# Offset convolutions: how the second four-row tile is filled

### What is the reference?

```python
x = x + _L2_conv_ref(_gn(x), ...)   # snake branch
x = x + _L3_conv_ref(_gn(x), ...)   # deformable (dcn) branch

# L2: 18 channels out of 32, group norm, tanh
off = conv3x3(x, w_off, pad=1) + b_off
off = jnp.tanh(group_norm(off, gn_off_g, gn_off_b, groups=9))

# L3: 18 offset channels and 9 modulation channels out of 32
offsets = conv3x3(x, offset_w, pad=1) + offset_b
mod = jax.nn.sigmoid(conv3x3(x, mod_w, pad=1) + mod_b)
...
out = out * mod.mean(axis=1, keepdims=True) + bias
```

### Which lines change?

`low` is filled as before by four copies out of `xn`. `high` is made out of `low`: its upper half (partitions 0 to 63) is the lower half of `low` at the same i, one copy of 64 partitions; its lower half (64 to 127) is the upper half of `low` at i+1, one copy of 64 partitions x 31 rows, and its last row i = 31, which `low` does not hold, comes from `xn` by two copies of 32 partitions x 130 elements. For the first image of a stage ACT makes two copies of `low`; DVE makes the other two and all of `high`. For the others DVE makes all of `low` behind the units 0 to 3 and the upper half of `high` behind unit 5, and ACT the lower half of `high` behind unit 4. The hunks of `dcn_offsets` are those of `snake_offsets` over again, and are left out.

```diff
@@ -623,33 +623,51 @@
     NU = NI // UI
     BANKS = 4
 
-    OF_ACT = [((0, 0), 0), ((0, 1), 2), ((0, 2), 4)]
-    OF_DVE = [((0, 3), 0), ((1, 0), 1), ((1, 1), 2), ((1, 2), 3), ((1, 3), 4)]
+    LOW_AT = (0, 1, 2, 3)
+    UPPER_AT, LOWER_AT = 5, 4
 
     def __init__(self, s, xn, top, left, w):
         self.xn, self.top, self.left, self.w = xn, top, left, w
         self.rows = [[s.sb(f"{n}{i}", [P, self.NI, W + 2]) for i in range(2)] for n in ("low", "high")]
         self.acc = [s.ps(f"acc{i}") for i in range(self.BANKS)]
-        self.moved_act, self.moved_dve = s.sem("moved_act"), s.sem("moved_dve")
+        self.low_moved = [s.sem("low_moved_01"), s.sem("low_moved_23")]
+        self.upper_moved, self.lower_moved = s.sem("upper_moved"), s.sem("lower_moved")
         self.conv_done = s.sem("conv_done")
 
     def bank(self, b, u):
         return self.acc[(b * self.NU + u) % self.BANKS]
 
-    def move(self, eng, copy, moved, share, b, u=None):
-
-        for (high, q), after in share:
-            if u is not None and u != after:
-                continue
-            if b >= 2:
-                eng.wait_ge(self.conv_done, (b - 1) * self.NU)
-            r0 = self.top - 1 + 2 * high + q
-            copy(self.rows[high][b % 2][C * q:C * q + C, :, :],
-                 self.xn[C * b:C * b + C, r0:r0 + 4 * self.NI - 3:4, self.left - 1:self.left + W + 1]).then_inc(moved, 1)
+    def move_low(self, eng, copy, q, b):
+
+        if b >= 2:
+            eng.wait_ge(self.conv_done, (b - 1) * self.NU)
+        r0 = self.top - 1 + q
+        copy(self.rows[0][b % 2][C * q:C * q + C, :, :],
+             self.xn[C * b:C * b + C, r0:r0 + 4 * self.NI - 3:4, self.left - 1:self.left + W + 1]).then_inc(self.low_moved[q // 2], 1)
+
+    def move_upper(self, eng, copy, b):
+
+        eng.wait_ge(self.low_moved[1], 2 * b + 2)
+        if b >= 2:
+            eng.wait_ge(self.conv_done, (b - 1) * self.NU)
+        copy(self.rows[1][b % 2][0:2 * C, :, :], self.rows[0][b % 2][2 * C:P, :, :]).then_inc(self.upper_moved, 1)
+
+    def move_lower(self, eng, copy, b):
+
+        eng.wait_ge(self.low_moved[0], 2 * b + 2)
+        if b >= 2:
+            eng.wait_ge(self.conv_done, (b - 1) * self.NU)
+        last = self.NI - 1
+        for q in (2, 3):
+            copy(self.rows[1][b % 2][C * q:C * q + C, last, :],
+                 self.xn[C * b:C * b + C, self.top + 4 * last + 1 + q, self.left - 1:self.left + W + 1])
+        copy(self.rows[1][b % 2][2 * C:P, 0:last, :], self.rows[0][b % 2][0:2 * C, 1:self.NI, :]).then_inc(self.lower_moved, 1)
 
     def wait_moved(self, pe, b):
-        pe.wait_ge(self.moved_act, (b + 1) * len(self.OF_ACT))
-        pe.wait_ge(self.moved_dve, (b + 1) * len(self.OF_DVE))
+        for low in self.low_moved:
+            pe.wait_ge(low, 2 * b + 2)
+        pe.wait_ge(self.upper_moved, b + 1)
+        pe.wait_ge(self.lower_moved, b + 1)
 
     def convolve(self, pe, b, u):
         for dx in range(3):
@@ -1155,7 +1173,8 @@
                 x = raw[b % 2][:, half * (conv.NI // 2):(half + 1) * (conv.NI // 2), :]
                 act.activation(x, x, ACT.Tanh, bias=coef[:, b, 1:2], scale=coef[:, b, 0:1]).then_inc(tanh_ready, 1)
 
-            conv.move(act, act_copy(act), conv.moved_act, conv.OF_ACT, 0)
+            for q in (0, 1):
+                conv.move_low(act, act_copy(act), q, 0)
             for b in range(GI):
                 for u in range(NU):
                     v = b * NU + u
@@ -1166,8 +1185,8 @@
                                    ACT.Identity, bias=k.vec('L2_conv_b_off')).then_inc(raw_ready, 1)
                     if b > 0 and u in (2, 3, 5):
                         (root, lambda x: squash(x, 0), lambda x: squash(x, 1))[(2, 3, 5).index(u)](b - 1)
-                    if b + 1 < GI:
-                        conv.move(act, act_copy(act), conv.moved_act, conv.OF_ACT, b + 1, u)
+                    if b + 1 < GI and u == conv.LOWER_AT:
+                        conv.move_lower(act, act_copy(act), b + 1)
             root(GI - 1)
             squash(GI - 1, 0)
             squash(GI - 1, 1)
@@ -1202,7 +1221,10 @@
                 link(dve.tensor_tensor(d[:, c], gm[:, c], coef[:, b, 0:1], ALU.mult))
                 dve.tensor_tensor(coef[:, b, 1:2], k.vec('L2_conv_gn_off_b'), d[:, c], ALU.subtract).then_inc(coef_ready, 1)
 
-            conv.move(dve, dve.tensor_copy, conv.moved_dve, conv.OF_DVE, 0)
+            for q in (2, 3):
+                conv.move_low(dve, dve.tensor_copy, q, 0)
+            conv.move_upper(dve, dve.tensor_copy, 0)
+            conv.move_lower(dve, dve.tensor_copy, 0)
             for b in range(GI):
                 for u in range(NU):
                     v = b * NU + u
@@ -1210,8 +1232,10 @@
                         (spread, coefficients)[u - 1](b - 1)
                     dve.wait_ge(raw_ready, v + 1)
                     dve.bn_stats(st[b % 2][:, u, :], raw[b % 2][:, u * conv.UI:(u + 1) * conv.UI, :].rearrange("p i w -> p (i w)")).then_inc(stats_done, 1)
-                    if b + 1 < GI:
-                        conv.move(dve, dve.tensor_copy, conv.moved_dve, conv.OF_DVE, b + 1, u)
+                    if b + 1 < GI and u in conv.LOW_AT:
+                        conv.move_low(dve, dve.tensor_copy, conv.LOW_AT.index(u), b + 1)
+                    if b + 1 < GI and u == conv.UPPER_AT:
+                        conv.move_upper(dve, dve.tensor_copy, b + 1)
                 aggregate(b)
             spread(GI - 1)
             coefficients(GI - 1)
...
```

### What does the profiler show before the change?

One profiled execution on the slowest core, in us unless ns is written; L12 is line 12 of the kernel. 1 busy time (PEld: TensorE's weight loads), 2 busy tenths in 40 slices (PEclk: granted clock), 3 DMA queues, 4 the chain that ended last, 5 costly groups with the idle time before them and its releaser, 6 DMA issues. The chain is left out here.

```text
span 3253.9 us, 86811 instructions
## 1 busy us (share of the span) xinstructions
PE 2535.6 (78%) x38693; PEld 1524.4 (47%) x38693; DVE 2033.3 (62%) x2903; ACT 1766.8 (54%) x1863; POOL 1152.9 (35%) x804
## 2 busy tenths in 40 slices
PE   1775894657999907599999917499997195999998
PEld 0675332215777702155555512177775032555555
DVE  5996565835555457367777666355554663777775
ACT  1111454754555538367667747355554483777765
POOL 0221000005555316544444310155552184444442
PEclk7877897778999958799999968799998596999999
DMA  2455733120111181222222250101112621222221
GB/s 63 117 155 127 120 52 154 54 27 19 35 25 31 26 316 31 51 77 83 83 84 88 75 215 8 29 22 32 29 29 87 247 50 50 84 87 81 83 83 62
DMA packets 244230, 257.77 MB, mean 79 GB/s; under 512 B 79572, under 2 KB 174344, under 8 KB 243848
## 3 DMA queue, kind: packets, MB, share of 16 engines
q1 hardware_dynamic: 234632, 218.58, 24.7%
q0 software_dynamic: 9216, 33.56, 2.5%
HBM read 153.52 MB, written 98.57 MB: 77 GB/s over the span
## 5 line engine op out<-in xcount | busy, mean ns | idle before, releaser
L2191 PE MATMUL dense_spread<-dense_cp,kept_spread_yx 32*128 32x512 f32 x2432 | 479.2, 665 | 67.1 <-DVE dense_cp L2350 59.8
L1461 ACT ACTIVATE snake_samp<-snake_s 128x1024 f32<-128x1024 f32 x320 | 321.2, 1023 | 299.6 <-PE snake_s L1391 299.2
L2370 DVE TENSOR_TENSOR dense_hat<-dense_spread,dense_hat 128x1024 f32<-128x1024 f32 x256 | 301.6, 1220 | 248.5 <-PE dense_spread L2191 248.5
L1524 DVE TENSOR_SCALAR snake_hat<-snake_spread 128x1024 f32<-128x1024 f32 x256 | 301.5, 1219 | 205.0 <-PE snake_spread L1369 205.0
L2295 ACT ACTIVATE dense_hat<-dense_spread 128x1024 f32<-128x1024 f32 x256 | 248.8, 1022 | 284.0 <-PE dense_spread L2191 277.9
L1391 PE MATMUL snake_s<-snake_hat,snake_xt 64*64 64x128 f32 x10240 | 337.6, 274 | 19.2 <-ACT snake_samp L1461 18.8
L2315 ACT ACTIVATE dense_samp<-dense_s 128x864 f32<-128x864 f32 (+1 forms) x384 | 299.2, 834 | 78.7 <-PE dense_s L2241 78.5
L2241 PEld LDWEIGHTS dense_s<-dense_hat,dense_xt 64*64 64x64 f32 x11264 | 267.9, 134 | 145.4 <-issue 95.5
L1391 PEld LDWEIGHTS snake_s<-snake_hat,snake_xt 64*64 64x64 f32 x10240 | 285.0, 133 | 85.8 <-issue 42.2
L657 PE MATMUL dcnoff_acc<-dcnoff_low,kept_w_off 128*64 128x512 f32 x384 | 174.8, 610 | 182.4 <-DVE dcnoff_high L647 178.4
L2241 PE MATMUL dense_s<-dense_hat,dense_xt 64*64 64x108 f32 x11264 | 308.9, 257 | 0.5
(11 more groups left out here) (325 smaller groups left out, 4809.0 us busy)
## 6 DMA issues: line engine op xcount, KB each, us to landing
dense_cp<-offs SPq DMA_DIRECT2D x576, 56.0 KB
x<-blur_x SPq DMA_DIRECT2D x16, 1024.0 KB, 5.1
pre<-snake_ob SPq DMA_DIRECT2D x32, 512.0 KB, 3.8
dense_xr<-x SPq DMA_DIRECT2D x64, 256.0 KB, 3.2
out<-dense_xr SPq DMA_DIRECT2D x64, 256.0 KB, 2.6
gateconv_low<-x SPq DMA_DIRECT2D x24, 512.0 KB, 9.3
dense_cp<-offs SPq DMA_DIRECT2D x256, 48.0 KB
offs<-dcnoff_cm SPq DMA_DIRECT2D x64, 144.0 KB
```

The source lines that it names most:

```text
L1461: act.activation(samp[u % 2][:, :, i * MS:(i + 1) * MS, :, :].rearrange("p b m t h -> p b (m t h)"), sample_at(u, i)[:, :, :], ACT.Copy).t ...
L1524: ins = dve.tensor_scalar(strided(hat[u % 2][:, 0:1], GUARD + (4 * tau + 2 * half) * SW * SR, [[8, 2], [SW * SR, 2], [SR, SW], [1, 8]]), s ...
L2191: return pe.matmul(bank[:, :], k.spread_yx[r, kind, :], cp[u % 2][r, tile, :], start=True, stop=True)
L2370: dve.tensor_tensor(h, p_hat[pair][:, :, :].rearrange("p t (r x) -> p (t r) x", x=W), h, ALU.mult).then_inc(main_ready, 1)
```

### How long did it take before?

| | before |
|---|---|
| median of 3 runs | 3254.23 us (3253.47 to 3257.26) |
| profiled execution: time, span | 3256.03 us, 3253.9 us |
| granted TensorE clock, mean | 0.883 |
| busy: PE, DVE, ACT, POOL | 78%, 62%, 54%, 35% |
| L657 PE matmuls of `snakeoff_low` (384) | 181.2 us busy, 139.4 idle before, until DVE `snakeoff_high` |
| L657 PE matmuls of `dcnoff_low` (384) | 174.8 us busy, 182.4 idle before, until DVE `dcnoff_high` (178.4) |

### Faster or slower?

About level: a run takes 0.25% less time than it did.

| | before | changed |
|---|---|---|
| median of 10 runs | 3255.32 us (3251.6 to 3258.51) | 3247.69 us (3245.39 to 3249.6) |
| ratio to before, 95% interval | | 0.9975 (0.9966 to 0.9985) |
| profiled execution: time, span | 3256.03, 3253.9 us | 3248.47, 3246.5 us |
| busy ACT, DVE, PE | 1766.8, 2033.3, 2535.6 us | 1669.0, 2024.7, 2531.8 us |

The kernel became 7.6 us faster, half of what was forecast, although ACT lost 98 us of work.

The account below looks back on a forecast made before the run. The prediction took the four stages to run one after another, with TensorE waiting on copies, so every saving reaches the end: 6 us at starts, 6 in dcn, 3 in snake, 15 in all, giving 3239 us, range 3231 to 3247.

Parts of the forecast that it names:

- The start of a stage: First image of each snake and dcn offsets stage: TensorE starts at about 10.3 instead of 11.8 us; 6 us in all.
- The premise: First image's copies: a copy costs by elements, not by partitions, so VectorE's last copies take some 2.6 us more.
- strongest counter-case: A 64-partition copy costs twice a 32-partition one; stages start 2.5 us later, about 3270 us; slower was given 0.04.
- The later images of the dcn stages: First to last eviction: ScalarE, with fewer copies, falls behind no more; 3 us a stage, 6 in all.
- The step that failed: Later dcn images: VectorE's last copy ends later in the image, but 1 us before TensorE wants it.
- the forecast value: Dcn stage, first to last eviction at TensorE's own cadence: 87.8 us, where it took 91.0.
- The step before it in the forecast: Dcn stages: the 3.2 us above TensorE's cadence are ScalarE running late with 11.3 us of copies an image.
- The snake stages: Image 2 about 1.3 us earlier, next boundary about 0.2; 1.5 us a stage, 3 in all.
- an earlier store of image 0: Snake stage: two copies leave the chain ahead of image 0's tanh, so image 2's wait ends about 1.3 us earlier.
- The sum: All four stages: 15 us, all reaching the end because the stages run one after another; 3239 us.

Follow-up runs that it names:

- the new loop alone: Changed kernel with each stage's first image filled by eight 32-partition copies as before, images 1 to 3 as in the change; 3252.80 us, ratio 0.9987.

### Why was the prediction half right?

**Main cause.** The change took 98 us of work off ScalarE, but mainly the start of each stage turned into time; in the later images TensorE waited for VectorE's copy of the upper half of the second tile (partitions 0 to 63, made behind unit 5; ScalarE makes the lower half, 64 to 127, behind unit 4). The step between two images was 3.45 us in the dcn stages and 4.02 us at the first step of the snake stages, against TensorE's own 2.57. That is 0.88 x 6 + 1.45 x 2 = 8.2 us that the change could have won and did not. With the upper half copied one unit earlier, and nothing else altered, every one of these steps fell to 2.57 or 2.58 us and the kernel took 3240.45 us, 0.9950 of before (0.9937 to 0.9964), where the change as it was made took 3247.69, 0.9975 (0.9966 to 0.9985).

**The start of a stage: right in the sum.** The forecast was that the first image's copies end 1.5 us earlier in each of four stages, 6 us in all. In the first snake stage they ended 10.29 us after their start instead of 11.74, and from first copy to first eviction the four stages gained 1.04, 2.41, 1.08 and 1.90 us, 6.4 in all. A single stage is too uncertain to be judged, but the sum is not: the four starts took 69.2 and 68.0 us in the two traces with the old start, and 61.5 to 62.7 in the four with the new one. The new start alone, put into the kernel before, gave 6.2 us by the stages and 3249.66 us. The premise, that a copy is paid by its elements in one partition and not by its partitions, held: 32 x 4160 and 64 x 4160 elements both took 2.32 us on VectorE, and 64 x 4030 took 2.25. So the forecast's strongest counter-case, that a 64-partition copy costs double and the time becomes 3270 us, is ruled out. The Trainium skill, in "VectorE: DVE Perf Modes", section "What auto-detection actually checks", says that a one-source operation from SBUF to SBUF takes the mode that moves two elements a cycle if the outermost dimensions of source and destination (those of length one left aside) are both even or equal. The trace agrees as far as it goes: the copy over 31 rows, an odd number on both sides, moved 4030 elements in 2.25 us, the same 1.79 elements a nanosecond as the copies over 32 rows. As the 31 rows lie one behind the other without a gap, no run shows whether VectorE took them as 31 rows or as one run of 4030 elements.

**The later images of the dcn stages: wrong.** The forecast was 3 us a stage, because ScalarE, with less to copy, would no longer fall behind; it was 0.5 and -0.1. The step that failed was the sentence that VectorE's last copy would end 1 us before TensorE wants it. It would have, had unit 5 been evicted in time: with ScalarE's copy moved from unit 4 to unit 3 the upper half ended 1 us before the image's last eviction. As the change was made, the copy stands in VectorE's program order behind its reduction of unit 5, that reduction waits for the unit's eviction, and the eviction stands on ScalarE behind the lower half, 0.63 + 3.56 us in one piece. In the first dcn stage VectorE waited 2.12 us for it, and the upper half ended at 1256.39 us, after TensorE's last matmul of the image had begun at 1255.35; TensorE started the next image at 1256.60. The chain was shown link by link: with the upper half behind unit 4 the late eviction does no harm and the stages took 87.9 us, the forecast value; with the lower half behind unit 3 the upper half ends in time at its old place, and the stages took 88.1 and 87.9.

The step before it in the forecast, that what the kernel before lost here was ScalarE running late, had only half of that wait. In the kernel before, too, TensorE's waits between images ended with a copy of VectorE's, its fifth; timelines of VectorE and TensorE, first dcn stage, start of image 1:

```profile
1258.31 2.57 DVE L647 COPY dcnoff_high<-xn 32x4160 f32<-32x4160 f32 x1
...
1260.98 0.61 PE L657 MATMUL dcnoff_acc<-dcnoff_low,kept_w_off 128*64 128x512 f32 x1 [0.96 <-issue]
```

The copy ends at 1260.88 and the matmul starts 0.1 us later, and so it is at every step of both dcn stages. ScalarE's copies came in further up: in image 0 VectorE waited 3.45 us for the eviction of unit 1, which stood behind one of them, and then worked without a pause from 1247.87 to 1260.88. The change leaves VectorE five copies an image, and the three waits of TensorE in the first dcn stage, 0.96, 0.90 and 0.37 us, became 0.66, 0.67 and 0.67. So one late copy of VectorE's took the place of another, and the sum of the waits hardly changed.

**The snake stages: near in size, by another road.** The forecast was 1.5 us a stage, 1.3 of it from an earlier store of image 0, for which image 2 waits; it was 1.9 and 0.4. The store did come earlier within its image, by 1.15 us in the first snake stage (the second tanh ended 20.25 us after the first eviction of image 1 instead of 21.40), but image 1 itself started 1.45 us late, behind the upper half. So counted from the stage's first eviction image 2 began later than before, at 54.65 and 54.35 us instead of 54.05 and 54.04, and image 3 no earlier. What was gained came within image 3, which took 15.56 and 17.27 us from first to last eviction instead of 17.75 and 17.73. The 15.56 is luck: in the other seven snake stages traced with the new loop it was 17.26 to 17.49 (the last section shows what was different). Without the wait for the upper half image 2 began 1.0 to 1.2 us earlier than before, about as forecast, and the stages gained 1.9 to 2.8 us, 0.4 to 1.3 more than forecast.

**The sum.** 6 us at the starts came true; of the 9 from the later images 2.7 did by the two traces, some 1.7 of them by the luck in one image 3, and 1.4 with the new loop alone. With the upper half one unit earlier, or the lower half one unit earlier, the kernel took 3240.45 and 3238.87 us, 16.8 and 18.4 below the 3257.24 of the kernel before beside them; the forecast was 15. What failed was one overlooked order of work between two engines, worth 8.2 us.

### What carries over to other kernels?

When a change thins out one engine's work and hangs a copy behind a unit of work on another engine, follow the copy's release through every engine's program order, not along the engine that makes it: a long instruction on a third engine delays the eviction that the copy stands behind. Here a forecast margin of 1 us stood against a piece of copying of 4.2 us, and hanging either copy one unit earlier was enough. The first image's copies, for which TensorE waits with no other image to work on, were the part whose saving reached the end as forecast.

### What did the runs show of the hardware?

GpSimd's additions and VectorE's copies hold one another up. First dcn stage of the changed kernel, timelines of GpSimd (the third row from a narrower window) and of VectorE:

```profile
1238.37 14.51 POOL L1964 TENSOR_TENSOR dcnoff_cm<-dcnoff_cm,dcnoff_pos 128x512 f32<-128x512 f32 x5 [16.29 <-DVE dcnoff_far L1978]
...
1311.06 1.27 POOL L1964 TENSOR_TENSOR dcnoff_cm<-dcnoff_cm,dcnoff_pos 128x512 f32<-128x512 f32 x1 [1.30 <-DVE dcnoff_far L1978]
...
1241.66 3.35 POOL L1964 TENSOR_TENSOR dcnoff_cm<-dcnoff_cm,dcnoff_pos 128x512 f32<-128x512 f32 x1
...
1238.25 2.32 DVE L645 COPY dcnoff_low<-xn 32x4160 f32<-32x4160 f32 x1
...
1241.31 2.57 DVE L645 COPY dcnoff_low<-xn 32x4160 f32<-32x4160 f32 x1
```

The first row merges five additions. Read one by one, the first four, each beside a copy, took 3.33 to 3.36 us; the fifth, beside none, took 1.27, as those of the last image do. The addition that starts at 1241.66 ends at 1245.01, which is 1.13 us after the end of the copy beside it (1241.31 + 2.57 = 1243.88): nearly all of its own 1.27 us lies behind that copy. The copy at 1238.25, which starts ahead of the first addition, takes 2.32 us, as copies do in the snake stages, where GpSimd adds nothing; the one at 1241.31 starts while that addition still runs (until 1238.37 + 3.33 = 1241.70) and takes 2.57. The Trainium skill, in "SBUF — State Buffer", section "SBUF: two separate sides", says that VectorE and GpSimd share one pair of ports, given to one instruction as an exclusive lock. The trace agrees: each grows by about what was left of the other when it began. It is not what made the upper half late: that copy took 2.32 us, and VectorE stood idle for 2.12 us before unit 5.

TensorE's slow restart can fall where it costs nothing. Engine windows of the first snake stage around image 3, the kernel before and then the changed one (stretch, its length, busy time of PE, PEld, DVE, ACT, POOL, granted clock, DMA share, GB/s):

```profile
690.00:697.00 7.00, 0.00 (x0) 0.00 (x0) 1.20 (x6) 2.00 (x4) 0.00 (x0) 0.84 0.27 32
697.00:702.00 5.00, 4.91 (x14) 1.89 (x16) 1.88 (x7) 1.38 (x2) 0.00 (x0) 0.54 0.00 0
```

```profile
676.00:686.00 10.00, 7.55 (x37) 2.34 (x35) 4.76 (x6) 9.31 (x9) 0.00 (x0) 1.00 0.05 7
686.00:690.00 4.00, 4.00 (x14) 1.53 (x12) 1.01 (x3) 0.00 (x0) 0.00 (x0) 0.57 0.46 58
690.00:698.00 8.00, 5.64 (x27) 1.76 (x23) 0.97 (x4) 1.76 (x3) 0.00 (x0) 1.00 0.31 40
698.00:702.00 4.00, 3.65 (x18) 1.49 (x20) 2.11 (x8) 2.12 (x4) 0.00 (x0) 1.00 0.00 0
```

Before, TensorE ran without a break (15.00 of 15 us to 687.64), then stood for 7.49 us while ScalarE waited for the store, and came back at a granted clock of 0.54, which is 1.2 GHz, the lower of its two levels, for most of the stretch, just when ScalarE needed its next unit. In the changed kernel it stood earlier as well, for 2.45 us until 685.54, because of the same late upper half (VectorE's copy ended at 685.32); the clock fell to 0.57 in the stretch from 686, when the store still held ScalarE and TensorE was ahead, and from 698 to 702 it had 1.00. The fourth unit's statistics then began 5.98 us after the image's first eviction instead of 8.17. In the second snake stage TensorE stood in the same way, but the clock fell a second time (0.72 in the stretch from 2050 to 2056), and the stage gained 0.4 us, not 1.9. The full clock at this place was not seen in any other of the traced snake stages, so the 1.9 is luck of one execution.
